# First attention layer: order of exponentials, next scores, key blocks and row sums, and fewer small steps

### Which function is being tuned?

```python
def _L0_attn_a_ref(hidden_states, Wq, Wk, Wv, Wo):
    ...
    draft = jnp.einsum('bhqd,bhkd->bhqk', qr, kr)
    draft = draft + jnp.where(causal_future, neg, jnp.asarray(0.0, dtype))
    num_remain = max(min(Sq, MIN_REMAIN), Sq - int(Sq * MASK_OUT))
    _, draft_indices = jax.lax.top_k(draft, num_remain)
    mask = jnp.full((B, H, Sq, Sq), neg, dtype)
    ...
    mask = mask.at[b_idx, h_idx, s_idx, draft_indices].set(0.0)
    mask = jnp.where(causal_future[None, None, :, :], neg, mask)
    scores = jnp.einsum('bhqd,bhkd->bhqk', qr, kr) / np.sqrt(HD).astype(np.float32) + mask
    attn = jax.nn.softmax(scores, axis=-1)
    out = jnp.einsum('bhqk,bhkd->bhqd', attn, v)
    out = out.transpose(0, 2, 1, 3).reshape(B, Sq, Dm)
    return out @ Wo.T
...
x = L0_attn_a_hidden_states
x = x + _L0_attn_a_ref(_layernorm(x, axis=-1), ...)
```

### What was edited?

Four things change in the first attention layer. ScalarE does the last three of a bundle's nine exponentials behind the fourth count and not behind the third. TensorE issues `scores(K + 1)` at key block 6 of `attend(K - 2)`, behind the flag and ahead of the last three key blocks' products, and all the row sums (products of the exponentials with ones) are done last in the iteration, behind `maxima(K + 1)`. VectorE calls `finalize(K - 3)` behind `first_step(K)` and not at the head of the iteration. Small VectorE steps are dropped or joined: the slope comes in negated from the host's table, so no step negates it; tau is written where it is read, without a copy; and `choose` does two products and one reduction over both, where it did product, reduction, product, reduction.

```diff
--- before.py
+++ after.py
@@ -50,7 +50,7 @@
 AIM = TOP
 A_REACH = 7
 A_BUNDLES = [(7, 0), (6, 1), (5, 2), (4, 3)]
-A_ARENA = 35584
+A_ARENA = 35712
 QK_ROPE = {"half": [(d + 16) % 32 for d in range(32)], "pairs": [d ^ 1 for d in range(32)]}
 
 
@@ -167,7 +167,7 @@
         a_OTst = a_take(2, 2, P)
         a_R = a_take(2, P)
         a_VX = a_take(SEQ // 4)
-        a_small = a_take(768)
+        a_small = a_take(896)
         at = [0]
 
         def tiny(*dims):
@@ -191,10 +191,11 @@
         a_w = tiny(6, 8)
         a_sigma, a_above = tiny(2, 8), tiny(2, 8)
         a_L = tiny(8, 9)
-        a_neg, a_tau = tiny(2, 8), tiny(2, 8)
+        a_neg = tiny(2, 8)
         a_OH = tiny(8, 8)
-        a_PR = tiny(8, 8)
-        a_low, a_high, a_good = tiny(8), tiny(8), tiny(8)
+        a_PR = tiny(16, 8)
+        a_low_high, a_good = tiny(2, 8), tiny(8)
+        a_low, a_high = a_low_high[:, 0, :], a_low_high[:, 1, :]
         ended_well = tiny(2)
         a_st = tiny(2, 6)
         a_mean = tiny(NT, 2)
@@ -392,7 +393,7 @@
             def scores(K):
                 par = K // 4 % 2
                 keys = a_KS[0:3 * HD, par, :]
-                for j, i, h in columns(K):
+                def one(j, i, h):
                     key, n = ("s", K, j, h), (i + 1) * P
                     s_acquire(key)
                     q, dst = a_QS[0:3 * HD, par, h, i * P:i * P + P], s_slot(key)
@@ -400,7 +401,8 @@
                         w = min(512, n - c)
                         pe.matmul(dst[:, c:c + w], q, keys[:, c:c + w], start=True, stop=(c + w < n))
                     pe.matmul(dst[:, n - P:n], ident16[:, :], future16[:, :], start=False, stop=True).then_inc(a["s_full"], 1)
-                if 0 in units(K):
+
+                def smallest():
                     key = ("max", K)
                     s_acquire(key)
                     dst = s_slot(key)
@@ -408,6 +410,11 @@
                         pe.matmul(dst[:, h * P:h * P + P], a_QS[0:3 * HD, par, h, 0:P], keys[:, 0:P], start=True, stop=False)
                         ins = pe.matmul(dst[:, h * P:h * P + P], ident16[:, :], future16[:, :], start=False, stop=True)
                     ins.then_inc(a["s_full"], 1)
+
+                for c in columns(K):
+                    one(*c)
+                if 0 in units(K):
+                    smallest()
 
             def flag(K):
                 key, w = ("flag", K), len(columns(K))
@@ -462,12 +469,14 @@
                     for h in range(HG):
                         pe.matmul(a_PVSM[HD * h:HD * h + HD, j, 0, :], a_V[:, par, kt, :], a_PT[:, n, h * P:h * P + P],
                                   start=(kt == 0), stop=(kt == i))
-                    if kt == i:
-                        for m in range(n - i, n + 1):
-                            for h in range(HG):
-                                ins = pe.matmul(a_PVSM[HD * h:HD * h + HD, j, 1, :], ones[:, 0:HD], a_PT[:, m, h * P:h * P + P],
-                                                start=(m == n - i), stop=(m == n))
-                ins.then_inc(a["pv_full"], 1)
+
+            def row_sums(K, n):
+                j, i, kt = blocks(K)[n]
+                for h in range(HG):
+                    ins = pe.matmul(a_PVSM[HD * h:HD * h + HD, j, 1, :], ones[:, 0:HD], a_PT[:, n, h * P:h * P + P],
+                                    start=(kt == 0), stop=(kt == i))
+                if n == len(blocks(K)) - 1:
+                    ins.then_inc(a["pv_full"], 1)
 
             for b in range(BATCH):
                 K0, K1 = 4 * NG * b, 4 * NG * (b + 1)
@@ -490,6 +499,10 @@
                             make(more[1])
                         if n == 1 and K0 <= K - 1 < K1:
                             flag(K - 1)
+                        if n == 1 and K + 1 < K1:
+                            if (K + 1) % 4 == 0:
+                                stacked((K + 1) // 4)
+                            scores(K + 1)
 
                     if more:
                         make(more[0])
@@ -499,10 +512,10 @@
                         between(0)
                         between(1)
                     if K + 1 < K1:
-                        if (K + 1) % 4 == 0:
-                            stacked((K + 1) // 4)
-                        scores(K + 1)
                         maxima(K + 1)
+                    if K - 2 >= K0:
+                        for n in range(9):
+                            row_sums(K - 2, n)
                 pe.wait_ge(a["s_free"], AT_S["flag", K1 - 1] + 1)
                 pe.wait_ge(a["wo"], 16 * KT * (b + 1))
                 for t in range(NT):
@@ -590,11 +603,11 @@
                             count(K, k)
                         if k < len(more):
                             made(more[k])
-                        if k < 3 and K - 2 >= K0:
+                        if k != 2 and K - 2 >= K0:
                             if K - 2 == K0 and k == 0 and b:
                                 for c in range(4):
                                     act.wait_ge(a["out"][c], 16 * 2 * b)
-                            exps(K - 2, k)
+                            exps(K - 2, min(k, 2))
                     if K + 1 < K1:
                         maxima(K + 1)
 
@@ -694,7 +707,7 @@
                 excess(K, 0)
                 t, s = a_t[:, K % 2], a_w[:, 1, 0:w]
                 step(dve.tensor_tensor(s, a_e[:, 0, 0:w], a_slope[:, K % 2, 0:w], ALU.mult))
-                dve.tensor_tensor(t[:, 1, 0:w], t[:, 0, 0:w], s, ALU.add).then_inc(a["t_new"], 1)
+                dve.tensor_tensor(t[:, 1, 0:w], t[:, 0, 0:w], s, ALU.subtract).then_inc(a["t_new"], 1)
 
             def next_step(K, k):
                 w = len(columns(K))
@@ -709,8 +722,7 @@
                 ch.mark(dve.tensor_tensor(span, span, per, ALU.mult))
                 ch.mark(dve.tensor_scalar(same, same, 0.0, None, ALU.is_gt))
                 step(dve.scalar_tensor_tensor(out=move, in0=move, scalar=A_REACH * A_REACH + 0.5, in1=e, op0=ALU.is_gt, op1=ALU.mult))
-                step(dve.tensor_scalar(per, a_slope[:, K % 2, 0:w], -1.0, None, ALU.mult))
-                step(dve.copy_predicated(span, same.bitcast(I32), per))
+                step(dve.copy_predicated(span, same.bitcast(I32), a_slope[:, K % 2, 0:w]))
                 step(dve.tensor_tensor(move, move, span, ALU.mult))
                 dve.tensor_tensor(t[:, k + 1, 0:w], t[:, k, 0:w], move, ALU.subtract).then_inc(a["t_new"], 1)
 
@@ -722,7 +734,7 @@
                 step(dve.tensor_scalar(above, e, 0.0, 2.0, ALU.is_gt, ALU.mult))
                 step(dve.tensor_scalar(sigma, above, -1.0, 1.0, ALU.mult, ALU.add))
                 ch.mark(dve.tensor_tensor(a_neg[:, K % 2, 0:w], e, sigma, ALU.mult))
-                step(dve.tensor_tensor(a_tau[:, K % 2, 0:w], t, sigma, ALU.mult))
+                step(dve.tensor_tensor(a_L[:, 0:w, 0], t, sigma, ALU.mult))
 
             def nearest(K, which):
                 own = [(x, c) for x, c in enumerate(columns(K)) if c[0] == which]
@@ -734,7 +746,7 @@
                 ch.reached(dve)
                 for x, (j, i, h) in own:
                     where, n = span_of(K, j, h)
-                    ch.mark(dve.scalar_tensor_tensor(out=a_D[:, where], in0=a_D[:, where], scalar=a_tau[:, K % 2, x:x + 1],
+                    ch.mark(dve.scalar_tensor_tensor(out=a_D[:, where], in0=a_D[:, where], scalar=a_L[:, x, 0:1],
                                                      in1=a_D[:, where], op0=ALU.is_ge, op1=ALU.subtract, reverse1=True))
                 ch.reached(dve)
                 for x, (j, i, h) in own:
@@ -742,15 +754,14 @@
 
             def choose(K):
                 w = len(columns(K))
-                L, OH, PR = a_L[:, 0:w, :], a_OH[:, 0:w, :], a_PR[:, 0:w, :]
+                L, OH = a_L[:, 0:w, :], a_OH[:, 0:w, :]
                 low, high = a_low[:, 0:w], a_high[:, 0:w]
-                ch.mark(dve.tensor_copy(L[:, :, 0], a_tau[:, K % 2, 0:w]))
                 step(dve.tensor_tensor(OH, a_neg[:, K % 2, 0:w].unsqueeze(2).to_broadcast([P, w, 8]),
                                        neg_iota.unsqueeze(1).to_broadcast([P, w, 8]), ALU.is_equal))
-                step(dve.tensor_tensor(PR, OH, L[:, :, 0:8], ALU.mult))
-                step(dve.tensor_reduce(low, PR, mybir.AxisListType.X, ALU.add))
-                step(dve.tensor_tensor(PR, OH, L[:, :, 1:9], ALU.mult))
-                step(dve.tensor_reduce(high, PR, mybir.AxisListType.X, ALU.add))
+                ch.mark(dve.tensor_tensor(a_PR[:, 0:w, :], OH, L[:, :, 0:8], ALU.mult))
+                step(dve.tensor_tensor(a_PR[:, 8:8 + w, :], OH, L[:, :, 1:9], ALU.mult))
+                step(dve.tensor_reduce(a_low_high[:, :, 0:w], a_PR.rearrange("p (s x) j -> p s x j", s=2)[:, :, 0:w, :],
+                                       mybir.AxisListType.X, ALU.add))
                 dve.tensor_tensor(a_good[:, 0:w], low, high, ALU.is_gt).then_inc(a["good"], 1)
                 dve.wait_ge(a["good"], K + 1)
```

(6 more changed lines are left out.)

### What does the profiler show before the change?

How to read it: one execution, slowest core, us unless ns; L and a number is a source line. 1 busy time by engine, 2 the same in 40 slices (tenths; PEclk the granted TensorE clock), 3 DMA queues, 4 the chain that set the end, 5 groups by cost and what they waited for, 6 DMA issues and landing times. The chain is left out here.

```text
span 6618.9 us, 78391 instructions
## 1 busy us (share of the span) xinstructions
PE 4642.3 (70%) x29040; PEld 2644.6 (40%) x29040; DVE 4099.8 (62%) x9403; ACT 2506.5 (38%) x5615; POOL 970.9 (15%) x713
## 2 busy tenths in 40 slices
PE   5514566655585555666556869679998989998698
PEld 2302333333343333333333435356554455563354
DVE  5898778787825878778877221466665266663212
ACT  3514565555613555565556110113333023332000
POOL 1101111011001111101110000053342134430000
PEclk7655677666687666676666889779998989999899
DMA  1000000000021000000000220200001200002301
GB/s 50 3 0 8 8 8 3 9 8 3 30 76 43 3 8 8 8 3 9 8 3 29 73 90 0 86 24 21 26 21 67 81 23 22 25 16 86 106 0 51
DMA packets 120563, 190.43 MB, mean 29 GB/s; under 512 B 28594, under 2 KB 78386, under 8 KB 120180
## 3 DMA queue, kind: packets, MB, share of 16 engines
q1 hardware_dynamic: 120180, 185.50, 8.3%
HBM read 135.13 MB, written 50.33 MB: 28 GB/s over the span
## 5 line engine op out<-in xcount | busy, mean ns | idle before, releaser
L567 ACT ACTIVATE junk<-a_arena 128x1024 bf16<-128x1024 f32 (+6 forms) x1792 | 1457.6, 816 | 468.8 <-DVE a_arena L697 412.5
L437 PE MATMUL bank<-QS,KS 97*128 97x512 f32 x576 | 399.6, 694 | 1032.7 <-ACT a_arena L575 855.4
L437 PEld LDWEIGHTS bank<-QS,KS 97*128 97x128 f32 x576 | 148.5, 258 | 1186.6 <-ACT a_arena L575 716.9
L1421 DVE TENSOR_REDUCE b_arena<-bank 128x1 f32<-128x512 f32 (+3 forms) x768 | 408.1, 555 | 319.8 <-PE bank L1112 182.7
L1308 ACT ACTIVATE b_arena<-bank 128x512 f32<-128x512 f32 (+3 forms) x768 | 339.6, 491 | 514.1 <-PE bank L1140 267.0
L891 POOL TENSOR_TENSOR a_arena<-a_arena,halves 128x4 f32<-128x4 f32 (+1 forms) x64 | 96.4, 1506 | 2811.7 <-DVE a_arena L672 2811.7
L1659 PE MATMUL bank<-arena 128*128 128x512 f32 x1024 | 488.1, 599 | 25.2 <-ACT arena L1723 25.2
L654 DVE TENSOR_SCALAR_CACHE_REDUCE a_arena<-bank 128x1024 f32<-128x1024 f32 (+6 forms) x448 | 351.3, 822 | 246.7 <-PE bank L402 243.8
L1501 POOL CAST QK_B<-b_arena 32x1024 fp32r<-32x1024 f32 x256 | 418.2, 1633 | 558.6 <-DVE b_arena L1404 523.9
L401 PE MATMUL bank<-KS,QS 96*128 96x512 f32 (+2 forms) x704 | 275.4, 467 | 293.7 <-DVE a_arena L654 249.5
L575 ACT ACTIVATE a_arena<-bank 128x512 f32<-128x512 f32 x576 | 321.4, 591 | 290.2 <-PE bank L442 274.8
(11 more groups left out here) (240 smaller groups left out, 9035.8 us busy)
## 6 DMA issues: line engine op xcount, KB each, us to landing
b_arena<-in_b_w SPq DMA_DIRECT2D x48, 512.0 KB, 3.5
a_arena<-n_L_attn_a_hidden_states SPq DMA_DIRECT2D x32, 512.0 KB, 3.5
arena<-x SPq DMA_DIRECT2D x32, 512.0 KB, 13.4
b_arena<-x SPq DMA_DIRECT2D x32, 512.0 KB, 4.4
a_arena<-in_a_wq SPq DMA_DIRECT2D x16, 512.0 KB, 3.7
ot<-a_arena SPq DMA_DIRECT2D x128, 64.0 KB, 1.7
a_arena<-in_a_wo SPq DMA_DIRECT2D x16, 512.0 KB, 6.9
a_arena<-ot SPq DMA_DIRECT2D x16, 512.0 KB, 7.3
```

Of the source, the lines that this page charges most:

```text
L437: pe.matmul(dst.rearrange("p (h n) -> p h n", h=HG), a_KS[0:97, par, kt * P:kt * P + P], a_QS[0:97, par, :, i * P:i * P + P], start=True, ...
L567: act.activation(a_junk[:, m % 2, 0:n], a_S[:, K % 2, where], ACT.Sign, bias=a_t[:, K % 2, k, x:x + 1], scale=-1.0, accum_out=a_acc[:, K % ...
L1421: dve.tensor_reduce(mxp[:, p, x:x + 1], S_bank[:, n % 2, 0:w], mybir.AxisListType.X, ALU.max).then_inc(q["s_free"], 1)
```

### How long did it take before?

| what | value |
|---|---|
| median of 3 runs | 6612.69 us (6607.02 to 6613.08) |
| the profiled execution's own time | 6620.98 us |
| its span | 6618.9 us |
| TensorE matmul busy | 4642.3 us (70%) |
| VectorE busy | 4099.8 us (62%) |
| ScalarE busy | 2506.5 us (38%) |
| GpSimd busy | 970.9 us (15%) |
| mean granted TensorE clock | 0.774 of full speed |

### Faster or slower?

New time over old: 0.9986, so close to no change.

The changed kernel takes 6602.88 us (median of 20 runs, 6594.17 to 6608.16) against 6612.28 us before (20 runs, 6604.95 to 6619.73). The ratio is 0.9986, with a 95% interval of 0.998 to 0.9993: 9.4 us faster. The profiled executions have spans of 6606.2 us after and 6618.9 us before. Of the 12.7 us between them 8.4 lie in the first attention layer (first addition of the second batch's output projection at 3717.45 and 3725.87 us) and 4.3 behind it, where both kernels have the same instructions, so those are no effect of the change's order.

What follows compares the result with a forecast made beforehand. VectorE was taken as the busiest engine in the first attention layer, about 3,500 of 6,619 us. Terms summed to -1.2 us per four bundles, -18 us over 15 groups: forecast 6,595 us, range 6,515 to 6,685.

Steps and rivals of the forecast that it cites:

- The gain at the scores: VectorE's wait for the next scores, first attention layer: scores ready when it comes, removing about 3.5 us in most bundles.
- The loss by the late finalize: TensorE's key block 2 waits for finalize, so ScalarE's second count starts late: some 2.5 us a bundle lost.
- The iteration with heavy projections: Every fourth bundle: row sums stand ahead of TensorE's projection, turning 5 us gained at the scores into about 2 us lost.
- The small steps: About 1 us less VectorE work, mostly ahead of a wait for a count; 0.2 us allowed as saved.
- The sum over four bundles: First attention layer: +2.0 - 0.5 - 0.9 - 1.8 = -1.2 us; over 15 such groups -18 us.
- The strongest way to the other side: Late maxima copies and row sums delay first count and projections 1.5 us a bundle: about 6,680 us; slower given 0.35.

Runs made afterwards that it cites:

- run 275: Not a follow-up run: in the changed kernel the row sums, done in one unbroken sequence, take 275 ns a product; that kernel takes 6602.88 us.

### Why was the prediction right in its time, and which of its terms were wrong?

The forecast was 6,595 us with a range of 6,515 to 6,685; the time was 6602.88 us, 9.4 us faster than before. The number is good in part by luck: errors cancel, and the 9 us do not lie where the forecast looked.

The main cause of so small a change is a gain and a loss of nearly the same size, and one wait shows it. Issuing the next scores ahead of the last key blocks, with the last exponentials behind the fourth count, took 6526.5 us alone (0.9871 of before). The rest of the change (finalize behind first_step, row sums last, fewer steps) brought that back to 6602.9 us, although the row sums last are worth 27 us in it (6630.2 us with them put back inside). In the changed kernel TensorE may not make key block 2 before finalize has read the output bank, ScalarE does exponential 2 ahead of the second count, and so the count begins 3.95 us behind the end of first_step. From 2100 to 3700 us finalize ended 369.0 us of TensorE's idle time ahead of key blocks, where before it ended 88.4. With TensorE's wait for the output bank moved behind key block 2, and nothing else altered, the count begins at once and the kernel takes 6481.3 us, 121 us less. So that run shows that it was the place of this wait that held the block; TensorE needs the bank free for its products with V alone.

What is left, 9 us, comes from the end of the two batches: the stretch from the last repair to the first output addition is 4.0 and 5.0 us shorter, while the regular iterations between sum to nearly nothing. Nothing in the forecast looked at the ends of the batches. The last bundle's attention runs there at the full 2.4 GHz (granted clock 1.00) in 12.4 us, where before it took 16.3 and 17.6 us (a mean of 0.59 in the second batch: 0.50, the 1.2 GHz level, for most of it and 1.00 at its end). What TensorE did before the clock rose is 72 row-sum products in one run. With them back inside the attention the last bundle took 12.3 us in one batch and 16.8 in the other, and in the two kernels that were built on the one before, 16.2 to 16.7 us in all four cases; with them last, 11.7 to 12.4 us in all four. The Trainium skill, page "TensorE: Matmul & The Clock Gate", section "Loop structure matters more than you think", says that whether the matmuls stay at the higher clock is set by the loop nest; the traces agree as far as the place of the row sums goes (12.4 against 17.6 us for the same products). The loop nest was not all of it here: with the row sums inside, the clock was up in one batch and not in the other, and with nothing but VectorE's small steps removed the first projections came at the lower clock more often.

Point by point:

- The gain at the scores was sized at 3.5 us a bundle. VectorE's idle time ahead of taking in the scores fell from 61.8 us to 28.7 (16.8 waiting for scores and 11.9 of other idle time) in 16 bundles, so 2.1 us each were gained. The term was right in kind and 1.4 us too large, since short waits between the scores of one bundle remain.
- The loss by the late finalize was sized at 2.5 us a bundle in three kinds of iteration. The chain of events was as predicted (3.95 us from first_step to the count; 4.9 were forecast, where the two parts given for it, 2.2 and 2.6 us, add up to 4.8). Taking the hold away gave 1.6, 3.9 and 2.9 us, a mean of 2.8. The term was about right.
- The iteration with heavy projections was forecast 2 us longer because row sums would stand ahead of the projection. This step failed, in sign: it got 3.0 us shorter (45.3 to 42.2, both rounded). The row sums were no addition: inside the attention of the kernel before they cost TensorE 369 ns a product, in one run 275, and put back inside they made this iteration 1.1 us longer, not shorter. And the first projection took 7.1 us, where before it took about 9.5 in eight of the twelve regular iterations of this kind. That second part goes with the early scores, as the kernel with the scores early alone has 7.1 us as well.
- The small steps were forecast at 0.2 us a bundle saved. Alone they made the kernel 0.2% slower (6629.0 us). This step failed as well: VectorE worked 42 us less and waited 59 us longer for counts and scores, and all regular iterations with heavy projections took 46.1 to 46.3 us, where before four of twelve took 43.6. How much they save or cost inside the full change wasn't tried. VectorE's busy time fell there by 8 us only (4099.8 to 4092.0), with as many instructions as with the steps alone: the first pass of the search for the exact threshold over the scores had a mean of 658 ns and not 615 (210 to 3550 us); why is open.
- The sum over four bundles (the iteration with heavy projections, then the three that follow it) was forecast as +2.0 - 0.5 - 0.9 - 1.8 = -1.2 us. Its last three terms are given without working: a gain of 3.5 and 0.2 against a loss of 2.5 would make -1.2 us in each of them. Measured the four are -3.0 + 2.2 + 1.3 - 0.7 = -0.2 us, about zero. The first iteration behind the one with heavy projections and the second got longer and not shorter. In one of the first kind that was read, the wait for the second count had grown from 6.24 to 8.03 us and that for the third count from 2.35 to 3.75 us; that the second of these grew because the products with V start late as well is argued, not shown.
- The strongest way to the other side, 1.5 us a bundle by late maxima copies and row sums, did not come about: with the hold on key block 2 gone and both still late, the kernel takes 6481.3 us, 2% less than before.

### What carries over to other kernels?

When an operation is moved behind another, list every engine that is released by it, and follow each to the next thing it must deliver: a step that costs VectorE the same in both places held two other engines here. Put a wait for a buffer directly ahead of the first instruction that writes the buffer, not at the head of the phase: here 121 us lay in the distance of one key block. And judge parts of a bundled change apart: here one part was worth 1.3%, another took nearly all of it back, and a part that only removes work lost 0.2% alone.

### What did the runs show of the hardware?

TensorE's clock is part of the order of work. The same 16 projection products took 7.1 us at the higher level and 9.6 us where they began at the lower, and the same last attention took 12.4 or 17.6 us. The clock does not follow TensorE's own order alone: removing 42 us of VectorE work, with TensorE's instructions and their order untouched, left the first projection at the slow value in all twelve regular iterations with heavy projections, where four of twelve had the fast one before, and made the kernel 0.2% slower. The slow first projections account for part of that; the iterations of the next kind grew by 1.0 us as well (46.5 to 47.5). Before, most of them took 46.1 us and some 47.5; with the steps gone nearly all took 47.5 to 47.6, and why was not followed up.

The output bank's reciprocal is dear for its place: 128 x 256 elements took 1.75 us, against 0.42 us for the product of the same size behind it. Two instructions of 2.2 us in all were thus enough to decide over the start of a count of 6 us on another engine.
